# GRU and RNN recurrent products as four 32-column TensorE tiles instead of one 128-column product

## The diff under test

A recurrent product of 128 output features is issued as four products of 32 output features each. Each takes 32 columns of the same matrix and writes 32 partitions of the same bank, over the same 8 columns. The semaphore is raised by the last of the four. Every other product stays a full 128x128 one.

```diff
+TILE_M = 32
...
+            def thin(bank, cols, w, rhs):
+
+                for col in range(0, P, TILE_M):
+                    last = mm(bank[at(col, TILE_M), cols], w[:, at(col, TILE_M)], rhs, False, False, True)
+                return last
...
                 for g in (1, 0):
-                    mm((ZR, HH)[g][:, at(step % CT * B, B)], gru_u[:, g, :], h, False, False, True).then_inc(gru_zr, 1)
+                    thin((ZR, HH)[g], at(step % CT * B, B), gru_u[:, g, :], h).then_inc(gru_zr, 1)
 
             def gru_cand_of(step):
                 pe.wait_ge(gru_rh, step + 1)
-                mm(HH[:, at(N + step % CT * B, B)], gru_u[:, 2, :], rh[:, :], False, False, True).then_inc(gru_hh, 1)
+                thin(HH, at(N + step % CT * B, B), gru_u[:, 2, :], rh[:, :]).then_inc(gru_hh, 1)
...
             def rnn_step(step):
                 if step:
                     pe.wait_ge(rnn_h, step)
-                mm(ZR[:, at(step % CT * B, B)], rnn_w[:, 1, :], h3[:, at(step * B, B)], False, False, True).then_inc(rnn_pre, 1)
+                thin(ZR, at(step % CT * B, B), rnn_w[:, 1, :], h3[:, at(step * B, B)]).then_inc(rnn_pre, 1)
```

## The computation

```python
def step(h, xs):                       # layer 1, GRU; h is 8 x 128, the matrices 128 x 128
    xzt, xrt, xht = xs
    z = jax.nn.sigmoid(xzt + h @ U_z + vz)
    r = jax.nn.sigmoid(xrt + h @ U_r + vr)
    hh = jnp.tanh(xht + r * h @ U + vh)
    h_new = (1.0 - z) * h + z * hh
...
def step(prev_h, xw_t):                # layer 3, RNN
    next_h = jnp.tanh(xw_t + prev_h @ Wh)
...
# the expert blocks of layers 1 to 3, per expert e:
hdn = gelu(flat @ w1[e] + b1[e]); out = out + (hdn @ w2[e] + b2[e]) * comb[:, e:e + 1]
```

## Where the time went without the edit

| | |
|---|---|
| median of 3 executions | 599.26 us (597.58 to 600.04) |
| profiled execution: span | 597.6 us |
| profiled execution: own time in the list of times | 597.58 us |
| TensorE matmul busy | 586.4 us (98%), 4002 instructions |
| TensorE weight load busy | 540.9 us (91%), 4002 instructions |
| VectorE, ScalarE, GpSimd busy | 336.0, 287.3, 137.6 us |
| granted TensorE clock, mean | 1.000 |
| chain that ended last | PE 88%, DVE 7%, issue 2%, ACT 2%, POOL 1% |

### Its profile

The page is one execution under the profiler, slowest core; times in us unless marked ns, Lnnn a source line. Parts: engine busy times, 40 slices in busy tenths (PEclk is TensorE's granted clock), DMA queues, the critical chain, the costliest instruction groups (busy, mean ns, idle before and its releaser), DMA issues.

```text
span 597.6 us, 11463 instructions
## 1 busy us (share of the span) xinstructions
PE 586.4 (98%) x4002; PEld 540.9 (91%) x4002; DVE 336.0 (56%) x1070; ACT 287.3 (48%) x955; POOL 137.6 (23%) x468
## 2 busy tenths in 40 slices
PE   8989999999999999999999999999999999999997
PEld 8779888899999999999999999989999899898996
DVE  3784645764554354454644555379795763775414
ACT  2466655655655455555555566666733323312210
POOL 3236233212222222222222220000211321312410
PEclk9999999999999999999999999999999999999999
DMA  9999900002001111001020021380503002002000
GB/s 251 310 318 130 79 5 1 2 2 72 1 1 32 43 36 38 1 5 68 5 69 2 0 73 69 75 141 2 177 1 107 6 6 108 4 6 106 10 0 10
DMA packets 55315, 35.45 MB, mean 59 GB/s; under 512 B 29993, under 2 KB 48985, under 8 KB 54745
## 3 DMA queue, kind: packets, MB, share of 16 engines
q1 hardware_dynamic: 52848, 33.93, 24.1%
q10 hardware_dynamic: 2408, 0.78, 0.7%
HBM read 34.06 MB, written 0.64 MB: 58 GB/s over the span
## 4 chain that ended last, share of the span: by engine, by line
PE 88%; DVE 7%; issue 2%; ACT 2%; POOL 1%; DVEq 0%; POOLq 0%
PE Y L1597 36%; PE U L1597 33%; PE ZR L1597 8%; PE HH L1597 8%; PE M L1597 3%; DVE acc_a L976 2%; DVE cmp_a L968 0%; ACT L816 0%; PE M L1613 0%; DVE rh L976 0%; DVE h L1077 0%; ACT cand_keep L781 0%; DVE acc_b L976 0%; DVE l_x_lo L968 0%; DVE h_gru L1060 0%
## 5 line engine op out<-in xcount | busy, mean ns | idle before, releaser
L803 ACT ACTIVATE gated<-U,b1T 128x256 f32<-128x256 f32 x256 | 106.7, 472 | 0.0
L1597 PE MATMUL U<-l_x_hi,l_up_hi 128*128 128x256 f32 x256 | 83.4, 326 | 0.0
L1060 DVE TENSOR_TENSOR_SCAN h_gru<-blend,cand_keep 128x16 f32<-128x16 f32 x128 | 25.2, 197 | 96.4 <-ACT cand_keep L781 83.5
L685 POOL TENSOR_SCALAR blend<-zr_s 128x8 f32<-128x8 f32 x128 | 26.5, 207 | 216.7 <-ACT zr_s L777 216.7
L785 ACT ACTIVATE h<-ZR,rnn_b 128x8 f32<-128x8 f32 x128 | 34.3, 268 | 78.5 <-PE ZR L1597 76.9
L1597 PE MATMUL U<-l_x_lo,l_up_hi 128*128 128x256 f32 x256 | 72.0, 281 | 0.0
L1597 PE MATMUL U<-l_x_hi,l_up_lo 128*128 128x256 f32 x256 | 71.6, 280 | 0.0
L1597 PE MATMUL Y<-gated,l_dn 128*128 128x256 f32 x256 | 69.6, 396 | 0.0
L781 ACT ACTIVATE cand_keep<-HH 128x8 f32<-128x8 f32 x128 | 22.9, 179 | 91.9 <-PE HH L1597 91.7
L1597 PE MATMUL U<-scaled_hi,l_up_hi 128*128 128x256 f32 x192 | 57.5, 299 | 0.0
L1597 PE MATMUL U<-scaled_lo,l_up_hi 128*128 128x256 f32 x192 | 54.2, 282 | 0.0
(11 more groups left out here) (280 smaller groups left out, 1363.0 us busy)
## 6 DMA issues: line engine op xcount, KB each, us to landing
l_bc<-dw SPq DMA_DIRECT2D x4, 1536.0 KB, 6.3
stage<-L_ffn_W_dram SPq DMA_DIRECT2D x4, 768.0 KB, 15.4
w_raw<-L_ffn_W_dram SPq DMA_DIRECT2D x12, 256.0 KB, 5.5
l_bc<-dmix SPq DMA_DIRECT2D x9, 256.0 KB, 3.8
l_bc<-dmix SPq DMA_DIRECT2D x3, 768.0 KB, 5.2
l_up_raw<-L_ffn_W_dram SPq DMA_DIRECT2D x1, 2048.0 KB, 11.7
l_up_raw<-L_ffn_w_dram SPq DMA_DIRECT2D x1, 2048.0 KB, 13.4
l_weighted<-dmix SPq DMA_DIRECT2D x3, 512.0 KB, 4.7
```

The lines of the kernel that those rows point to most:

```text
L685: nc.gpsimd.tensor_scalar(z_part, zr_s[:, 0, :], 0.5, 0.5, ALU.mult, ALU.add)
L803: last = nc.scalar.activation(gated[:, n % 4, h * N:(h + 1) * N], U[n % 2][:, h * N:(h + 1) * N], ACT.Gelu, bias=b1T[:, col:col + 1])
L1060: v.tensor_tensor_scan(out=h_gru[:, at(step % CT * 2 * B, 2 * B)], data0=blend[:, :], data1=cand_keep[:, :], initial=0.0, op0=ALU.mult, op ...
L1597: return nc.tensor.matmul(out, lhsT, rhs, start=start, stop=stop, skip_group_check=shared)
```

## Measured

The kernel now needs 4.8% more time.

The changed kernel takes 627.18 us (626.0 to 628.74, 4 executions), the kernel before 598.42 us in the same comparison (597.04 to 600.04, 4 executions): +28.8 us, a ratio of 1.0483 with a 95% interval of 1.0453 to 1.0514. It is slower. The executions of either kernel fall into two groups some 2.4 us apart (597.0 and 597.6 against 599.3 and 600.0 us before, 626.0 and 626.1 against 628.3 and 628.7 us after), so a single pair of times can be off by that much.

What follows compares the result with a forecast made beforehand. The prediction took TensorE to bound the kernel: 599 us, less 28 us saved by tiles side by side, plus 108 us for 384 visits to narrow tiles, makes 679 us, range 585 to 735.

Steps and rivals of the forecast that it cites:

- TensorE as the bound: Whole kernel: TensorE's matmuls are busy 586.4 of 597.6 us, so a recurrent product's cost goes straight into the end, 512 times.
- A whole product at 0.22 us: Recurrent product before the change: two full weight loads of 0.11 us each, with 8 columns behind each, 0.22 us.
- The price of the switch: Between whole and narrow tiles: 0.19 us lost going in, 0.09 coming back, at 384 visits, 108 us added.
- The saving of the product: Recurrent products gain only where tiles load side by side: at most half, 512 x 0.11 = 56 us; 28 us counted.
- The sum: Whole kernel: 599 us, less 28 for the products, plus 108 for the switches, makes 679 us.
- The strongest other side: Delays at 12 and 25 us were issue, not drain; tiles load side by side: 46 us less, 553 us; chance 0.24.
- A price by the number of instructions: Experiments' rival for narrow products: loss goes by load and matmul pairs, 28.8 us for 3072 extra; no chance given.

## Afterwards

### Why the prediction had the direction and missed the size

The main cause of the result: every time TensorE goes from whole-array products to narrow tiles and back it loses 0.32 us, and the kernel does that 384 times. A kernel that kept all products whole and only added one tiny 32-column product at 256 places went from 597.44 to 680.41 us; in the traces its 256 places got 81.2 us longer, 0.32 us each on average. The four tiles do work side by side and save 0.164 us per product, so visits with two products (the GRU gates) break even, and the 256 visits with one product (candidate, RNN step) lose 0.155 us each at the median. With the gates alone in tiles the kernel took 597.06 us, ratio 0.9992 (0.9974 to 1.0011), so all of the 28.8 us comes from the candidate and the RNN.

Point by point:

- TensorE as the bound: right. Its matmuls are busy for 98% of the span before and after, and what a recurrent product or a visit costs went into the end nearly whole.
- A whole product at 0.22 us, set by two full weight loads: right behind fp32r matmuls, where 0.228 us lie between its first load and the next. Behind a 256-column fp32 matmul it was 0.326 us, but there the way into narrow tiles is longer by the same 0.1 us, so the difference isn't touched.
- The price of the switch, read as 0.19 us in and 0.09 us out from two places in the set-up of the kernel before, 0.28 us x 384 = 108 us: the mechanism was right and the size slightly low. In the steady part it is 0.205 in and 0.114 out, 0.319 us, 384 x 0.319 = 122 us. The way out was read from a load of 8 rows by 128 columns, another kind of small tile than the 128x32 ones of the change, so that it came near 0.114 was partly luck. The Trainium skill, "TensorEngine Tiling (Array Packing)", Key Properties, says that a change of the tiling mode drains TensorE; the traces agree, as the first load of the other width starts 0.07 us before the end of the last whole matmul (260.82 us for a matmul from 260.61 to 260.89), and does so whether that matmul lasts 0.28 us or, in fp32, 0.38 us (medians of the changed kernel).
- The saving of the product: this is the step that failed. The prediction reasoned that loads cost by their columns, so that eight loads in a row take the 0.22 us of before, took half a product (0.11 us) as the most that tiles side by side could save, and counted half of that: 512 x 0.055 = 28 us. Measured, the four tiles load almost at once: a narrow product takes 0.064 us, saves 0.164 us, and 512 x 0.164 = 84 us. Four added products of 32 columns cost 0.060 us when each has its own tile and 0.225 us when all share one. The reasoning by columns held for one tile; the mistake was to cap what four tiles save at half a product, where they saved 0.164 of 0.228 us. The same section of the Trainium skill says that different tiles load weights and multiply in parallel, and these two runs agree.
- The sum: 122 - 84 = 38 us instead of the 108 - 28 = 80 us of the prediction. The visits in the traces come to 31.3 us. Most of the 7 us between the two are candidates and RNN steps that had waited for their data before: there the way into narrow tiles lies partly within the wait, and the prediction charged the full price everywhere. At the median's 0.155 us the 256 visits would have lost 39.7 us; they lost 32.0. Of these 7.7 us, 5.9 are the 35 visits whose first load had waited for data. Another 2.3 us went from the stretches between the visits. That makes 29 us, and 28.8 us were measured.
- The strongest other side, no drain and tiles side by side for a time of 553 us: its first half fell with the kernel that only adds the visits, its second half is true, and more so than it said (0.064 us per product, not 0.13).

A price by the number of instructions was the other explanation of a loss. Two tiles of 64 outputs issue 1024 extra pairs instead of 3072, and took longer, 646.44 us: each product then takes 0.117 us, as only two tiles work side by side, and the visit costs about the same (0.305 us). That excludes it.

What isn't shown: how much of the 0.205 us on the way in is a true drain of the array and how much the lost overlap of a load with the matmul ahead of it. Both end with that matmul in the trace, and no run here parts them. The price by place is taken in a kernel that TensorE bounds; what it costs where the engine idles anyway is seen only in the 35 visits that had waited, which became 0.5 us shorter in all.

### What to carry to other kernels

Count visits and products apart: on this chip a visit of narrow column tiles between whole-array products cost 0.32 us on TensorE, and a 128x128 fp32 product with 8 columns saved 0.164 us when split into four tiles, so it takes at least two such products next to each other in the program order to break even. By these prices a third would gain some 0.17 us, an estimate that no run here tests. Where products come singly between whole ones, leave them whole. When a trace has only one small tile of a kind, it tells the price of its load, but not what four of them cost together: keep the full range from one after the other to all at once in the sum.

### What the runs showed of the hardware

- Column tiles load side by side: eight fp32 loads of 128x32 into four tiles, with their matmuls, pass in 0.064 us, 8 ns per pair. Into one tile they take 0.21 us, 27 ns per pair. Two tiles of 64 columns take 0.117 us for four pairs.
- A load's own record doesn't show this: its mean is 108 ns with four tiles and 112 ns with one. Only the distance from group to group does.
- The way into narrow tiles is the same for both widths: behind a 256-column fp32r matmul, the first narrow load comes 0.325 us after the last whole load with 32 columns and 0.324 us with 64. The way back, the part of the first narrow product's time up to the next whole load that a second one doesn't repeat, is 0.114 us with 32 and 0.101 us with 64.
- It does depend on the matmul ahead: the first narrow load starts 0.208 us after the start of a 256-column fp32r matmul and 0.308 us after that of an fp32 one, 0.07 us before the end of either.
